# Two cross attentions with moved divisions, scores and keys, and a triangle solve moved into the mixer's projection

## What was changed

In both cross attentions the division by the softmax's sum (`normalize`, with the transposes `to_queries` on PE ahead of it) goes ahead of the last two maxima; the projection of the next keys and values (`project_kv`, `take_kv`) goes behind the turned outputs; the turned maxima (`turn_max`) go to the end of the iteration, behind the output projection. The order of the shared banks follows, and iteration B has an order of its own.

```diff
 DVE
-                    if valid(i + 2):
-                        take_kv(i + 2)
+                    if valid(i - 1):
+                        normalize(i - 1)
                     if valid(i + 1):
                         maximum(i + 1, 2)
...
                         maximum(i + 1, 3)
                         split_maxima(i + 1)
-                    if valid(i - 1):
-                        normalize(i - 1)
+                    if valid(i + 2):
+                        take_kv(i + 2)
 PE
-                    if valid(i + 2):
-                        project_kv(i + 2)
+                    if valid(i - 1):
+                        to_queries(2 * (i - 1))
+                        to_queries(2 * (i - 1) + 1)
                     if valid(i):
                         scores(i, 1)
                     if valid(i + 1):
                         scores_for_max(i + 1, 3)
-                    if valid(i - 1):
-                        to_queries(2 * (i - 1))
-                        to_queries(2 * (i - 1) + 1)
-                    if valid(i - 2):
+                    if valid(i - 2) and i != B:
                         turn_x(i - 2)
                     if valid(i - 1):
                         turn_outputs(i - 1)
+                    if valid(i + 2):
+                        project_kv(i + 2)
+                    if valid(i - 1):
+                        project_output(i - 1)
+                    if i == B:
+                        turn_x(i - 2)
                     if valid(i + 1):
                         turn_max(i + 1)
-                    if valid(i - 1):
-                        project_output(i - 1)
```

```diff
+                    if i == NPAIR - 1:
+                        begin_solve(0)
+                        solve_columns(0, range(1, 10))
                     if now:
                         normalize(i)
...
+                solve_columns(0, range(10, CHUNK - 1))
+                finish_solve(0)
+                begin_solve(1)
+                solve_columns(1, range(1, CHUNK - 1))
+                finish_solve(1)
...
+                def solve_columns(g, columns):
+                    for j in columns:
+                        n = CHUNK - 1 - j
+                        prod = product[:, 0:n * j].rearrange("p (i c) -> p i c", i=n)
+                        nc.vector.tensor_tensor(prod, spread(T[:, g, j + 1:, j], j),
+                                                T[:, g, j, 0:j].unsqueeze(1).to_broadcast([P, n, j]), ALU.mult)
+                        dve.drain()
+                        nc.vector.tensor_tensor(T[:, g, j + 1:, 0:j], T[:, g, j + 1:, 0:j], prod, ALU.add)
+                        dve.drain()
...
+                    sp.wait_ge(gram_out, 16 * (NPAIR if g else NPAIR - 1))
+                    sp.wait_ge(conv_ready, BETA * NPAIR)
...
 PE
                         long_conv(i, 0)
+                        long_conv(i, 1)
                         turn_back(i)
-                        for x in range(1, 4):
-                            long_conv(i, x)
+                        long_conv(i, 2)
                         grams(i)
+                        long_conv(i, 3)
```

More of the change, by code:

```diff
@@ L819, in _ @@
                 for i in ITERATIONS:
-                    if half and valid(i - 2):
+                    if half and valid(i - 2) and i <= B:
                         round_out(i - 2)
@@ L836, in _ @@
                         take_ot(i - 1)
+                    if half and i == B:
+                        round_out(B - 1)
+                    if i == B:
+                        take_xt(i - 2)
+                    if half and valid(i + 2):
+                        round_kv(i + 2)
                     if valid(i + 1):
@@ L936, in add_residual @@
                         dve.drain()
+                        if b:
+                            dve.wait_ge(x_ready, TB * b)
                         nc.vector.tensor_tensor(y[:], out16[:], core.x_of(b), ALU.add).then_inc(y_ready, 1)
                     else:
+                        if b:
+                            dve.wait_ge(x_ready, TB * b)
                         dve.wait_ge(bias_added, b + 1)
@@ L1533, in block_mixer_project @@
     QUADS = P // CHUNK
+    NGROUP = B * NCH * MH // P
+    GB = B // NGROUP
     LEAD = 4 * MID_GROUPS - 1
@@ L1538, in block_mixer_project @@
     UNITS = BETA + 1
+    MID_UNITS = (0, 3)
     with ExitStack() as ctx:
@@ L1564, in block_mixer_project @@
         gram = sb("gram", [P, NT, MH, CHUNK])
+        row_beta = sb("row_beta", [P, NGROUP, CHUNK])
+        T = raw[:].rearrange("p a c b n -> p (a c b n)")[:, 0:NGROUP * CHUNK * CHUNK]\
+            .rearrange("p (g i j) -> p g i j", g=NGROUP, i=CHUNK)
+        inverse = squares[:, 0:2, :].rearrange("p x (i j) -> p (x i) j", j=CHUNK)
+        product = squares[:, 2, :]
         weights_in = core.semaphore("mp_weights_in")
@@ L1575, in block_mixer_project @@
         v_stored = core.semaphore("mp_v_t_stored")
-        shifted_in = core.semaphore("mp_shifted_in")
+        shifted_in = [core.semaphore(f"mp_shifted_{c}_in") for c in range(KC)]
         v_turned = core.semaphore("mp_v_turned")
@@ L1593, in block_mixer_project @@
         gram_out = core.semaphore("mp_gram_stored")
+        triangles_cut = core.semaphore("mp_triangles_cut")
+        rows_in = [core.semaphore(f"mp_triangle_rows_{g}_in") for g in range(NGROUP)]
+        solved = core.semaphore("mp_triangles_solved")
+        solved_out = core.semaphore("mp_solved_stored")
         def iteration(i):
@@ L1601, in iteration @@
             if i >= 0:
-                units += [("m", 4 * i + x) for x in range(4)] + [("g", 2 * i + x) for x in range(2)]
+                units += [("m", 4 * i + x) for x in range(3)] + [("g", 2 * i + x) for x in range(2)]
+                units += [("m", 4 * i + 3)]
             return units
@@ L1623, in shift @@
                                      scratch.v_all[:, :, (2 * i + b) * SEQ:(2 * i + b + 1) * SEQ]).then_inc(v_stored, 16)
+                def shift(i, c):
                     sp.wait_ge(v_stored, 32 * (i + 1))
                     if i:
[L1626 to L1631, removed]
+                        sp.wait_ge(lm_done, 4 * (i - 1) + 2 + 2 * c)
+                    quads = slice(c * QUADS, (c + 1) * QUADS)
+                    for j in range(4):
+                        for b in range(2):
+                            sp.dma_start(shifted[j * CHUNK:(j + 1) * CHUNK, b, quads, LEAD - j:LEAD - j + SEQ],
+                                         scratch.v_t[2 * i + b].rearrange("(q r) n -> r q n", r=CHUNK)[:, quads, :])\
+                                .then_inc(shifted_in[c], 16)
                 def rows(to, i):
@@ L1649, in store_rest, with load_row_betas, load_triangles, store_solved @@
                                  gram[:].rearrange("p t h j -> p t (h j)")).then_inc(gram_out, 16)
+                def load_row_betas(g):
+                    for n, s in enumerate(beta_out):
+                        sp.wait_ge(s, 16 * (NPAIR // 2 if g or n == 0 else NPAIR // 2 - 1))
+                    for h in range(MH):
+                        sp.dma_start(row_beta[slice(h, P, MH), g, :], scratch.beta[g * GB:(g + 1) * GB, h, :, :])\
+                            .then_inc(rows_in[g], 16)
+                def load_triangles(g):
+                    sp.wait_ge(gram_out, 16 * (NPAIR if g else NPAIR - 1))
+                    sp.wait_ge(conv_ready, BETA * NPAIR)
+                    for h in range(MH):
+                        sp.dma_start(T[slice(h, P, MH), g, :, :], scratch.gram[g * GB:(g + 1) * GB, :, :, :, h, :]
+                                     .rearrange("b u c i j -> (b u c) i j")).then_inc(rows_in[g], 16)
+                def store_solved(g):
+                    sp.wait_ge(solved, g + 1)
+                    for b in range(GB):
+                        sp.dma_start(scratch.solved.rearrange("n h j b i -> (n h) j b i")[:, :, g * GB + b, :],
+                                     inverse[b * NCH * MH:(b + 1) * NCH * MH, :, :]).then_inc(solved_out, 16)
                 sp.wait_ge(consts, 1)
-                shift(0)
+                store_v_t(0)
+                for c in range(KC):
+                    shift(0, c)
                 for i in range(NPAIR):
@@ L1655, in _ @@
                     if i + 1 < NPAIR:
-                        shift(i + 1)
+                        store_v_t(i + 1)
+                        shift(i + 1, 0)
+                    if i >= NPAIR - 2:
+                        load_row_betas(i - (NPAIR - 2))
                     store_rest(i)
-                for s in (v_out, k_out, gram_out):
+                    if i >= NPAIR - 2:
+                        load_triangles(i - (NPAIR - 2))
+                    if i + 1 < NPAIR:
+                        shift(i + 1, 1)
+                for s in (v_out, k_out):
                     sp.wait_ge(s, 16 * NPAIR)
-                for s in beta_out:
-                    sp.wait_ge(s, 16 * NPAIR // 2)
+                for g in range(NGROUP):
+                    store_solved(g)
```

(66 more changed lines are left out.)

21 lines of the change are left out of this document (10 added, 11 removed).

## The computation

```python
# cross attention: 16 heads of 16, 77 keys (layer 1: bf16 projections and a mask)
scores = einsum('bhqd,bhkd->bhqk', Q, K) / sqrt(Dh)
weights = softmax(scores); attn = einsum('bhqk,bhkd->bhqd', weights, V)
return attn @ Wo.T + bo

# the mixer's delta rule: a triangular system for each chunk of 32 tokens and head
T = -einsum('bhnid,bhnjd->bhnij', kbc, kc)          # k * beta against k
T = where(tri_strict, T, 0.0)
for i in range(1, 32):
    T[..., i, :i] += einsum('bhnj,bhnji->bhni', T[..., i, :], T[..., :, :i])
T = T + eye(32)
u = T @ (v * beta); w = T @ (k * beta)
# then a scan over the 8 chunks: S, o
```

## The kernel as it stood

| what | before |
|---|---|
| median of 3 runs | 2018.07 us (2016.91 to 2019.35) |
| profiled execution | 2022.79 us, span 2021.1 us |
| PE busy | 1584.1 us (78%) |
| DVE busy | 931.4 us (46%) |
| ACT busy | 653.2 us (32%) |
| POOL busy | 427.3 us (21%) |
| mean granted clock of PE | 0.871 |

### One profiled run, no edit

How to read it: one execution, slowest core, us unless ns; L and a number is a source line. 1 busy time by engine, 2 the same in 40 slices (tenths; PEclk the granted TensorE clock), 3 DMA queues, 4 the chain that set the end, 5 groups by cost and what they waited for, 6 DMA issues and landing times. The chain is left out here.

```text
span 2021.1 us, 35841 instructions
## 1 busy us (share of the span) xinstructions
PE 1584.1 (78%) x13318; PEld 1141.4 (56%) x13338; DVE 931.4 (46%) x2339; ACT 653.2 (32%) x1704; POOL 427.3 (21%) x482
## 2 busy tenths in 40 slices
PE   6999999985888599959940667885488548999985
PEld 3667777763555478724410552444244427999974
DVE  3566666652334355557626214664355251222216
ACT  2434444431333265624410114340244202333320
POOL 2445555531000100022110000111100063111112
PEclk9999999996899699979975878887588758999997
DMA  6771111101000400033421331000100344555533
GB/s 216 230 229 43 43 43 43 43 22 39 1 1 1 141 1 1 1 79 100 111 64 28 88 77 55 1 1 0 46 1 1 123 163 156 181 182 182 182 122 112
DMA packets 134226, 159.40 MB, mean 79 GB/s; under 512 B 55456, under 2 KB 106056, under 8 KB 132776
## 3 DMA queue, kind: packets, MB, share of 16 engines
q1 hardware_dynamic: 130648, 147.73, 24.9%
q0 software_dynamic: 3408, 9.38, 1.3%
HBM read 99.13 MB, written 41.16 MB: 69 GB/s over the span
## 5 line engine op out<-in xcount | busy, mean ns | idle before, releaser
L3059 ACT ACTIVATE eb_hidden<-PS,eb_tile_bias 128x128 f32<-128x128 f32 x312 | 89.2, 368 | 225.9 <-PE PS L3298 225.9
L3298 PEld LDWEIGHTS PS<-eb_xt,eb_up 128*128 128x128 f32 x1248 | 154.1, 195 | 4.8 <-DVE eb_xt L3162 0.9
L3298 PE MATMUL PS<-eb_xt,eb_up 128*128 128x128 f32 x1248 | 154.7, 278 | 0.5 <-DVE eb_xt L3162 0.5
L3309 PE MATMUL PS<-eb_down,eb_hidden 128*128 x624 | 147.4, 379 | 0.0
L474 PE MATMUL PS<-XT,sa_wqk 128*128 128x256 f32 x512 | 130.7, 400 | 13.3 <-DMA sa_wqk<-in_sa_wqk 12.4
L325 ACT ACTIVATE sa_probs<-PS,sa_neg_max 128x128 f32<-128x128 f32 (+1 forms) x256 | 104.1, 422 | 62.1 <-DVE sa_neg_max L385 61.6
L3309 PEld LDWEIGHTS PS<-eb_down,eb_hidden 128*128 128x128 f32 x624 | 112.6, 190 | 12.1
L269 POOL TENSOR_TENSOR sa_swapped<-sa_swapped,sa_sin 128x512 f32<-128x512 f32 x64 | 88.3, 1379 | 131.0 <-DMA sa_swapped<-sa_raw 131.0
L3186 DVE TENSOR_SCALAR eb_yrow<-PS,eb_row_weight 128x256 f32<-128x256 f32 x39 | 18.9, 484 | 208.9 <-PE PS L3309 208.9
L474 PEld LDWEIGHTS PS<-XT,sa_wqk 128*128 128x128 f32 x512 | 94.5, 194 | 35.8 <-DMA sa_wqk<-in_sa_wqk 12.4
L3024 POOL DMA_INDIRECT eb_pairs<-eb_yrow,eb_row_to_i x39 | 37.4, 960 | 243.4 <-DVE eb_yrow L3186 243.4
(11 more groups left out here) (444 smaller groups left out, 3432.0 us busy)
## 6 DMA issues: line engine op xcount, KB each, us to landing
eb_up<-in_eb_up SPq DMA_DIRECT2D x39, 1024.0 KB, 5.6
eb_rows_in<-empty_rows SPq DMA_DIRECT2D x18, 1040.0 KB, 7.3
sa_swapped<-sa_raw SPq DMA_DIRECT2D x256, 64.0 KB, 2.0
mp_shifted<-mixer_v_t SPq DMA_DIRECT2D x32, 256.0 KB, 6.7
eb_down<-in_eb_down SPq DMA_DIRECT2D x8, 1024.0 KB, 16.5
eb_xrow<-eb_rows_in SPq DMA_DIRECT2D x39, 130.0 KB, 4.5
eb_pair<-eb_pairs SPq DMA_DIRECT2D x8, 512.0 KB, 4.2
ea_up<-in_ea_up SPq DMA_DIRECT2D x8, 384.0 KB, 7.5
```

The lines of the kernel that those rows point to most:

```text
L3059: nc.scalar.activation(hidden[:, h % 2, m, :], half_banks(h)[:, m, :], ACT.Relu, bias=tile_bias[:, h // 2, n:n + 1])
L3298: last = mm(half_banks(h)[:, m, :], up[:, j % UB, c, (h % 2) * (HB // 2) + m, :], xt[:, j % 2, c, :], start=c == 0, stop=c == KC - 1)
L3309: last = mm(PS[:, 4 + j % 2, a * D:(a + 1) * D], hidden[:, h % 2, m, a * P:(a + 1) * P], down[:, bass.ds(e, 1), (h % 2) * (HB // 2) + m, : ...
```

## Measured

The edit saved 4.5% of the run time.

| | before | after |
|---|---|---|
| median | 2018.71 us (2016.91 to 2024.76, 4 runs) | 1928.84 us (1924.66 to 1929.82, 4 runs) |
| profiled execution | 2022.79 us, span 2021.1 us | 1927.91 us, span 1926.2 us |
| PE busy | 1584.1 us (78%) | 1549.1 us (80%) |
| DVE busy | 931.4 us (46%) | 938.4 us (49%) |
| mean granted clock of PE | 0.871 | 0.892 |

The ratio is 0.9546, with a 95% interval of 0.9521 to 0.9571: 89.9 us less by the medians.

A forecast was written before the change was run, and what follows sets the result against it. The prediction took DVE to bound the mixer's solve stretch and PE the first cross attention. Gains of 34 + 28 + 12 = 74 us gave 1944 us, between 1924 and 1974.

The forecast's parts named there:

- The mixer's term: Mixer: the solve starts behind the last pair's sums, scan near 1076 instead of 1107.6: 32 us, plus 2 for keys.
- DVE's end: Mixer's solve: sums end at 1009.42, two groups take 50 us, other work some 9, so DVE ends near 1069.
- The 2 us credited to keys loaded by ACT: Mixer: a gain of 2 us for keys loaded by ACT, added to the 32 us of the earlier scan.
- The first attention's term: First cross attention, bound by PE: waits for division and copied outputs and most of the slow stretch go, 28 us.
- the 3.5 us for each of 8 iterations: First attention, per iteration: waits of 1.83 and 0.57 us and most of the half-speed stretch of eight products go.
- The second attention's term: Second cross attention: a 1.60 us wait at the same place; 1.5 us gained in each of 8 iterations, 12 us.
- late keys would eat most of the gain: Second attention: keys come ready just as the next scores need them, so only 1.5 us an iteration was taken.
- the keys' projection as filler: First attention: with the division ahead of two maxima, the keys' projection fills PE so that both waits go.
- The way to a slower kernel: Attentions: late keys hold PE at half speed, 4.5 us in each of 16 iterations, ending near 2056; slower had chance 0.03.

## Review

### Why the prediction was right, and where it was mis-sized

The kernel took 1928.84 us; 1944 was forecast, with a range from 1924 to 1974. The forecast added 34 us for the mixer, 28 for the first attention and 12 for the second. The first term was right; the other two were together some 20 us too small, which brought the time close to the range's lower end.

**The main cause.** Two chains of DVE that PE and the rest of the chip waited for were hidden. The triangle solve, a block of its own in which PE stood still for 72 us, now starts as soon as the last pair's sums are done and runs while that pair is finished: with the new mixer and the old attentions the kernel took 1986.27 us beside 2024.68 of the kernel before, and the solve's stretch, up to the scan's first subtraction, was 33 us shorter (109.6 to 76.2). In the attentions most of PE's waits for the division and the maxima that DVE makes at the end of an iteration are gone, and PE runs nearly always at its full clock (granted 0.97 instead of 0.90 in the first attention, 0.93 instead of 0.83 in the second): the first attention fell from 182.6 to 146.1 us, the second from 155.5 to 132.1.

**The mixer's term, 34 us, was right.** The forecast put DVE's end about 59 us after the last pair's sums, from durations of single instructions (60 for each group, a fixed 0.16 us and 1.05 ns an element). DVE ended 60.0 us after them (971.01 to 1031.05); 240 elements took 0.41 us, as the formula gives. The Trainium skill ("VectorE: DVE Perf Modes", section "The TRN2 errata — SBUF-src ops pay a fixed extra latency per instruction") says that VectorE's instructions on data in SBUF pay a fixed extra cost each, whatever their size. The trace agrees that a fixed part is there: half the elements cost 0.41 instead of 0.66 us. So splitting the solve in two groups made DVE's columns longer, 50.3 us instead of 34.9, which the earlier start pays back. The 8.67 us that PE had waited for the shifted copies also went, but PE then waits 6.40 us for DVE's division of the last pair, so that is not what shortened the stretch. That the order on DVE bounds it is shown by moving nine columns behind that division: from the sums' start to the first subtraction it then took 80.1 us, where six executions with the columns ahead took 74.5 to 75.4. The 2 us credited to keys loaded by ACT were too much: from the scan's first product to its first subtraction it is 7.25 us instead of 8.12, and no run has this change alone.

**The first attention's term, 28 us, was too small: 36.5, or 32.9 against a second execution of the old attention.** The mechanism held: PE waited for DVE's division and then ran, in most iterations, at half speed. The term that was mis-sized is the 3.5 us for each of 8 iterations, the two waits and most of the slow output projection, though the forecast read it in one of the slowest iterations. From the first to the fifth output projection an iteration fell by 4.6 us, from 21.5 to 16.9. The forecast left out a third wait, 0.41 us for a maximum behind DVE's copy of the keys, and that the half speed could go on into the next iteration's scores: 1.40 and 1.36 us, where the same products take 0.79 and 1.10 at full speed.

```profile
586.98 0.79 PE L1030 MATMUL PS<-ca_k,ca_q 64*128 64x308 f32 x4 [0.41 <-DVE ca_neg_max L902]
...
596.64 1.40 PE L1030 MATMUL PS<-ca_k,ca_q 64*128 64x308 f32 x4
597.96 1.36 PE L1051 MATMUL PS<-ca_q,ca_k 32*77 32x256 f32 x16
```

Nor were the eight alike: the part ahead of the first output projection fell by 15.8 us (52.0 to 36.2), where waits of 2.1 to 2.4 us for the maxima had stood, and the stretch from the sixth to the end did not fall (27.4 and 28.5). Filling the wait with useless products, everything else as before, raised the granted clock of this attention from 0.90 to 0.96 and PE's own work fell by 10.1 us, so the half speed comes from the waiting. The Trainium skill ("TensorE: Matmul & The Clock Gate", section "A second HAM failure mode: psum-queue depth-cycling") tells of a kernel whose short idle times between groups of products made the clock swing between its two levels, 1.2 and 2.4 GHz. The trace agrees: the eight products behind waits of 1.83 and 0.57 us took 3.75 us and those without 1.89.

**The second attention's term, 12 us, was half of the 23.4 measured.** The step that failed is that late keys would eat most of the gain. They do make PE wait, 0.78 us at the head of an iteration, but they save more than that: with the division and the turned maxima moved and the keys at their old place this attention took 143.9 us, with the keys late 132.1. And the clock no longer falls (0.93 granted against 0.83): of the 23.4 us, 12.5 are the same instructions done faster (busy 116.8 to 104.2 us).

**What the forecast didn't see: one wait covers the next.** It gave the gain to the division, with the keys' projection as filler. With the division moved and the rest of the attention at its old places the first attention took 169.2 us, with the keys and the turned maxima moved and the division at its old place 167.7, with all of it 146.1, against 179.0 with none. The wait for the division had covered a wait for the split maxima, 1.0 to 1.3 us in the same place and from the same engine; the trace shows it as soon as the division is moved alone. With the turned maxima moved too, a wait of 0.83 us for ACT's copy of the outputs stands there, and only the late keys' projection fills that. Iteration by iteration: 21.2 us with the old order, 19.0 with the division moved, 18.6 with the turned maxima too, 16.9 with the keys too. So the keys' projection is worth nearly as much as the division (1.7 and 2.2 us). That the totals of the two pieces tried alone add up to so much less than the whole is only in part this: by the iteration they give 3.4 of 4.3 us in the first attention and 3.2 of 3.3 in the second, and the part ahead of the first output projection, where most of the rest lies, took 52.0 and 48.1 us in two executions of the same code.

**The way to a slower kernel** that the forecast named was that late keys would hold PE at half speed. The wait came, the half speed did not.

### What to carry to other kernels

When an engine waits for another at the end of an iteration, list everything that the other does there: removing the wait that ended last bares the next one in the same place, and a piece tried alone can show less than it gives in the end. Compare such pieces by the iteration rather than by the whole stretch, whose start and end differ from run to run. Where PE waits a little in every iteration, price the wait with the products behind it, from rows at both speeds and over several iterations; half of the gain here was speed and not idle time. A serial block on one engine is worth splitting, at the cost of more instructions, if its first part's inputs are ready while other engines still work.

### What the runs showed of the hardware

Short waits are enough to bring PE to half speed, but not each time. Behind waits of 1.60 and 0.53 us one iteration of the first attention before the change kept full speed (1.97 us for the eight products) and a later one, behind the same waits, did not (3.63 us). Of the eight output projections in that execution three took 1.97 us and five 3.09 to 3.75. The same old attention took 182.6 and 179.0 us in two executions, busy 150.2 and 146.7 us, so a few us of its time are a matter of how often the clock fell.

```profile
570.42 0.66 PE L1110 MATMUL PS<-ident,XW 128*128 128x128 f32 x4 [1.60 <-DVE ca_o L928]
...
572.58 1.97 PE L1101 MATMUL PS<-ca_wo,ca_ot 128*128 128x256 f32 x8 [0.53 <-ACT ca_ot L798]
...
613.31 0.66 PE L1110 MATMUL PS<-ident,XW 128*128 128x128 f32 x4 [1.60 <-DVE ca_o L928]
...
615.47 3.63 PE L1101 MATMUL PS<-ca_wo,ca_ot 128*128 128x256 f32 x8 [0.53 <-ACT ca_ot L798]
```

Useless products on a waiting PE made the kernel faster: with the new mixer and the old attentions it took 1986.27 us (four runs, 1983.12 to 1988.26), with seven such products in each iteration 1973.15 (1969.83 to 1976.81). The attentions were 6.3 and 4.0 us shorter, and all eight output projections of the first took 1.96 or 1.97 us.
